# A recurrence on eight cores: GpSimd's first products in two instructions, its mask at the turn of the block, VectorE's first decay moved

## The chip, the cores and the metric

One Trainium2 chip, all 8 cores. Each core computes its own two of the 16 batches at the end, but runs the first part for all 16. The time is that of the device in microseconds for the slowest core.

## What is computed

A decoder of two layers. The first layer: attention with 16 heads of 64, a recurrence over 128 tokens against a context, and a gated sparse layer; the second: windowed attention, cross attention and a mixture of experts, each followed by a layer norm. The change is in the recurrence:

```
def step(W, x_t):                                  # W: (batch, out, in), one x_t of a token
    pre = jnp.einsum('boi,bi->bo', W, x_t)
    y_t = jax.nn.sigmoid(pre)
    dW = jnp.einsum('bo,bi->boi', y_t, x_t) - (y_t ** 2)[..., None] * W
    W_new = W + lr * dW                            # lr = 1/128
    return (W_new, y_t)
_, m_traj = lax.scan(step, W_init, jnp.swapaxes(X, 0, 1))
```

Each row of W is scaled by 1 - lr y² and x y is added, so the next tokens' `pre` follow from W_init's product, from earlier y and from the products of pairs of tokens (the Gram matrix). No W is formed.

## The kernel before

The output rows are on the 128 partitions, the 16 batches (B) along the free side. The 128 tokens go in NBLK = 16 blocks of C = 8. Block k uses buffers j = k % 2. Every engine has a function `slot(k, j)` with its work on block k, in the order in which it is issued; `blocks` calls it for k = 0 to 15. Engines meet by semaphores alone (`wait_ge`, `then_inc`), and each engine works its queue in order.

**A step s of a block.** ScalarE makes y from PN by a sigmoid (L938), then `sq` = lr y² (L943), then copies y into the coefficients CF (L944). VectorE scans (L1011) the next step's value from y and the block's table W[j] in PSUM, into PN; ScalarE's next sigmoid waits for that. Then VectorE scales what later steps hold (`decay`, L1003: near row s + 2, then the far rows), adds GpSimd's products of the pairs (near sum L1030, sum of the rest L1037), and decays the coefficients of the steps so far (`rec_CF`, s + 1 rows of 16 elements; the widths 16, 32, ... 128 tell the step). GpSimd makes those products `gt`, n = 6 - s rows of 16, when y is there (L776). Step 0 of a block also has the far sum L1026 of what earlier blocks give. Steps 6 and 7 have no products.

**The turn.** Behind step 7's decay of the coefficients TensorE transposes them (L847), ScalarE keeps the result (L933), TensorE multiplies it with the masked Gram tiles `gm` (L851 near, L852 rest), and VectorE adds `t0` (L984, L993 to L995), which starts the next block. VectorE's reciprocal (L989) gives `RA`, with which GpSimd scales the coefficients to U (L785); TensorE transposes U (L857), ScalarE keeps it (L949) for the products of blocks two and more further on.

**The mask.** TensorE makes Gram tiles (`grams`, L821), ScalarE copies them to `graw` (`keep_gram`, L913; `keep_gram(0)` in step 1 of block 0, `keep_gram(k + 1)` behind step 7 of block k), and GpSimd masks them into `gm` (L761), 384 wide for even numbers and 256 for odd. Before, `mask(k)` stands behind the last products of block k.

**The clock keepers.** In even blocks TensorE runs 8 products of no use (L139) behind each sigmoid of steps 4 to 7 (`beside_steps`), ahead of the turn's transpose in its queue.

Of the kernel before, what the change touches and what calls it, by code (L numbers as in the profile page):

```python
# [12 lines left out]
ALU = mybir.AluOpType  # L13
# [3 lines left out]
B, S, D = 16, 128, 128  # L17
CORES = 8
OWN = B // CORES
P = 128  # L20
# [18 lines left out]
C = 8  # L39
NBLK = S // C  # L40
# [13 lines left out]
def need(eng, sem, value):  # L54

    if value <= 0:
        return
    eng.wait_ge(sem, value)


def decoder_program(nc, a, out):
    with ExitStack() as ctx:
# [472 lines left out]
        def recurrence(XTt, YT, more_loads):  # L535
# [2 lines left out]
            (far_gram_ready, far_gram_kept, rp_ready, rpb_ready, gram_ready, gram_kept, masked_ready, prod_ready,  # L538
             gb_ready, gb_kept, far_ready, ct_ready, ct_kept, near_ready, t0_ready, u_ready, ut_ready, ut_kept,
             p_ready, pr_ready, y_ready, yt_ready, sq_ready, gt_ready, q_ready, qr_ready, rest_ready, cy_ready, fin_ready, ra_ready,  # L540
             zero_ready, next_ready, third_ready,
             c_loaded) = [s_(w) for w in (
                 "far_gram_ready far_gram_kept rp_ready rpb_ready gram_ready gram_kept masked_ready prod_ready "
                 "gb_ready gb_kept far_ready ct_ready ct_kept near_ready t0_ready u_ready ut_ready ut_kept "
                 "p_ready pr_ready y_ready yt_ready sq_ready gt_ready q_ready qr_ready rest_ready cy_ready fin_ready ra_ready "
                 "zero_ready next_ready third_ready "
                 "c_loaded").split()]
            g_stored = [s_(f"g_stored{i}") for i in range(2)]
            g_landed = [s_(f"g_landed{i}") for i in range(GRING)]
# [9 lines left out]
            with ExitStack() as scope:  # L559
# [14 lines left out]
                coefs = lambda j, rows: CF[:, j, rows, :]  # L574
                fresh = lambda j, rows: YC[:, j, rows, :, 2]
# [157 lines left out]
                gt = lsb("gt", [P, 2, C - 2, B])  # L733
# [17 lines left out]
                @block.gpsimd  # L751
                def _(pool):
                    def mask(g):
                        width = 3 - g % 2

                        pool.wait_ge(gram_kept, g + 1)
                        if g % 2 == 0:
                            need(pool, rp_ready, g // 2)
                        else:
                            need(pool, rpb_ready, g // 2 + 1)  # L760
                        nc.gpsimd.tensor_tensor(gm[g % 2][:], graw[g % 2][:], same[:].unsqueeze(1).to_broadcast([P, width, CB]),  # L761
                                                ALU.mult).then_inc(masked_ready, 1)

                    def slot(k, j):
                        for s in range(C - 2):
                            n = C - 2 - s

                            if s == 0 and k == 0:
                                pool.wait_ge(gb_kept, 1)
                            if s == 0 and k:  # L770
                                pool.wait_ge(g_landed[k % GRING], landed_by(k))
                            pairs = GW[:, k % GRING, s, s + 2:C, :] if k else \
                                GB[:, first[s]:first[s] + B * n].rearrange("p (t b) -> p t b", b=B)

                            pool.wait_ge(y_ready, C * k + s + 1)
                            nc.gpsimd.tensor_tensor(gt[:, s % 2, 0:n], pairs, fresh(j, s).unsqueeze(1).to_broadcast([P, n, B]),  # L776
                                                    ALU.mult).then_inc(gt_ready, 1)
                        if k < NBLK - 1:
                            mask(k)
                        if k < NBLK - 2:  # L780

                            pool.wait_ge(ra_ready, k + 1)
                            pool.wait_ge(cy_ready, C * k + C)
                            need(pool, ut_ready, k)
                            nc.gpsimd.tensor_tensor(U[:], coefs(j, slice(1, 1 + C)), RA[:].unsqueeze(1).to_broadcast([P, C, B]),  # L785
                                                    ALU.mult).then_inc(u_ready, 1)

                    blocks(pool, slot)

                @block.sync  # L790
# [169 lines left out]
                def _(dve):  # L960
# [4 lines left out]
                    def slot(k, j):  # L965
# [31 lines left out]
                        for s in range(C):  # L997
                            n = C - 2 - s
# [3 lines left out]
                            pair = C * k + s  # L1002
# [12 lines left out]
                            if n > 0:  # L1015
# [13 lines left out]
                                dve.wait_ge(gt_ready, (C - 2) * k + s + 1)  # L1029
                                nc.vector.tensor_tensor(both(s + 2), twice(row(s + 2)), twice(products[:, 0:1]),  # L1030
                                                        ALU.add).then_inc(pr_ready, 1)
                                if s == 0:
                                    dve.wait_ge(rest_ready, RESTS * k + 1)
                                    decay(rest(s + 3), rest(s + 3), n - 1).then_inc(qr_ready, 1)
                                if n > 1:
# [3 lines left out]
                            need(dve, cy_ready, pair)  # L1039
                            if s:  # L1040
                                dve.wait_ge(fin_ready, pair)
                                decay(coefs(j, slice(0, s + 1)), coefs(j, slice(0, s + 1)), s + 1).then_inc(fin_ready, 1)
                            else:
                                decay(coefs(j, slice(0, 1)), coefs(1 - j, slice(0, 1)), 1).then_inc(fin_ready, 1)

                    blocks(dve, slot)

# [776 lines left out]
```

## Time and profile before

| | us |
|---|---|
| median of 3 runs (548.24 to 548.54) | 548.26 |
| the profiled execution | 548.8 |
| its span, core 1, the longest of 8 (541.9 to 547.0) | 547.0 |
| TensorE, VectorE, ScalarE, GpSimd busy in the span | 457.6, 403.0, 384.6, 171.2 |

The span runs from the first to the last instruction of the slowest core. The rows of the trace further down are of core 1 where they name no other. A row of the timeline has the start in us from the start of the span, the duration in us, engine, line, operation, output <- inputs, the count of instructions merged, and in brackets the idle time of the engine ahead of it with what ended it. PE is TensorE, PEld its weight loads, DVE VectorE, ACT ScalarE, POOL GpSimd.

### The profile page before, as it was taken

The numbers are of one execution on the slowest core, as the hardware profiler recorded it, in microseconds if no ns is written. First come the engines' busy times: TensorE is split into PE (matmuls) and PEld (weight loads), VectorE is DVE, ScalarE is ACT, GpSimd is POOL, SyncE is SP. The second block draws the span as 40 slices with busy tenths as digits, with TensorE's granted clock in tenths as the row PEclk, the third lists the DMA queues.
The fourth block names the chain that finished last, engine by engine and source line by source line (L and its number), as shares of the span: only waits on it lengthen the run. The fifth ranks groups of instructions, "written<-read, shape, count | busy, mean of one in ns | idle before, by whom it ended". The sixth has DMA issues, their size and how long they took to land. (4 is left out here: it accounts for less than half of the span.)

```text
span 547.0 us, 10239 instructions; the slowest of 8 cores (541.9 to 547.0 us)
## 1 busy us (share of the span) xinstructions
PE 457.6 (84%) x2459; PEld 351.3 (64%) x2459; DVE 403.0 (74%) x1934; ACT 384.6 (70%) x1392; POOL 171.2 (31%) x260
## 2 busy tenths in 40 slices
PE   6999999999999999875557886788678189898895
PEld 3787888888888888654235664566454147465794
DVE  1689888999898989654587878778776965263665
ACT  1699999999999999741466666666645539282762
POOL 0135334443433323341234433334323750000000
PEclk8899999999999999997657776677589579698998
DMA  8760000000000000051311222122000000000000
GB/s 175 212 234 1 1 1 2 1 2 0 2 0 2 1 1 1 1 180 79 117 41 54 61 72 88 58 74 84 2 2 0 1 0 2 0 2 1 1 1 10
DMA packets 9123, 21.42 MB, mean 39 GB/s; under 512 B 2508, under 2 KB 5384, under 8 KB 8296
## 3 DMA queue, kind: packets, MB, share of 16 engines
q1 hardware_dynamic: 8984, 20.25, 12.4%
q10 hardware_dynamic: 80, 0.52, 0.4%
q8 instruction: 20, 0.33, 0.2%
q14 instruction: 39, 0.32, 0.2%
HBM read 19.79 MB, written 0.19 MB: 37 GB/s over the span
## 5 line engine op out<-in xcount | busy, mean ns | idle before, releaser
L241 POOL TENSOR_TENSOR a_P<-a_P,a_rl 128x512 f32<-128x512 f32 x64 | 66.6, 1040 | 123.0 <-DVE a_rl L485 123.0
L394 ACT ACTIVATE a_P<-a_E,a_least 128x128 f32<-128x128 f32 x256 | 99.9, 396 | 0.0
L492 DVE CUSTOM_DVE_ANT_0 a_E<-a_sp,causal 128x128 f32<-128x128 f32 x256 | 58.0, 283 | 0.5 <-PE a_sp L146 0.5
L938 ACT ACTIVATE rec_YC<-rec_PN 128x32 f32<-128x32 f32 x128 | 29.8, 233 | 37.2 <-DVE rec_PN L1011 21.2
L444 DVE TENSOR_TENSOR a_ZL<-a_zp,a_ZH 128x512 fp32r<-128x512 f32 x57 | 39.5, 693 | 17.3 <-ACT a_ZH L380 15.4
L776 POOL TENSOR_TENSOR rec_gt<-rec_GW,rec_YC 128x96 f32<-128x96 f32 (+2 forms) x90 | 32.2, 358 | 54.6 <-ACT rec_YC L938 53.3
L394 ACT ACTIVATION_READ_ACCUMULATOR a_P<-a_E,a_least 128x1 f32 x256 | 49.3, 192 | 0.0
L511 DVE TENSOR_TENSOR a_PTL<-a_tp,a_PTH 128x512 fp32r<-128x512 f32 x64 | 43.6, 682 | 3.2 <-ACT a_PTH L420 3.0
L523 DVE TENSOR_TENSOR a_OL<-a_op,a_OH 128x512 fp32r<-128x512 f32 x64 | 43.6, 681 | 1.0 <-ACT a_OH L426 1.0
L1003 DVE SCALAR_TENSOR_TENSOR rec_CF<-rec_sq,rec_CF 128x16 f32<-128x16 f32 (+7 forms) x128 | 37.1, 290 | 7.2 <-ACT rec_sq L943 6.1
L426 ACT CAST a_OH<-a_op 128x512 fp32r<-128x512 f32 x64 | 37.8, 590 | 6.0 <-PE a_op L146 3.0
L329 PE MATMUL a_tp<-ident,a_P 128*128 128x128 f32 x256 | 38.5, 273 | 0.7 <-POOL a_P L241 0.7
L420 ACT CAST a_PTH<-a_tp 128x512 fp32r<-128x512 f32 x64 | 37.9, 592 | 0.3 <-PE a_tp L329 0.3
L329 PEld LDWEIGHTS a_tp<-ident,a_P 128*128 128x128 f32 x256 | 31.7, 141 | 9.3 <-POOL a_P L241 1.5
L1011 DVE TENSOR_TENSOR_SCAN rec_PN<-rec_YC,rec_W 128x64 f32<-128x64 f32 x112 | 31.3, 279 | 4.0 <-ACT rec_YC L938 2.0
L380 ACT CAST a_ZH<-a_zp 128x512 fp32r<-128x512 f32 x57 | 33.4, 586 | 1.1 <-PE a_zp L146 1.0
L943 ACT ACTIVATE rec_sq<-rec_YC 128x16 f32<-128x16 f32 x128 | 29.5, 230 | 4.2
L1133 POOL TENSOR_TENSOR rstd<-rstd,half 128x4 f32<-128x4 f32 (+1 forms) x8 | 7.1, 889 | 76.6 <-DVE rstd L1589 65.8
L144 PE MATMUL a_op<-a_PTH,a_XSH 128*128 128x512 f32 x64 | 30.8, 481 | 0.3 <-DVE a_PTL L511 0.2
L139 PEld LDWEIGHTS rec_np<-still 128*128 128x128 bf16 x288 | 21.0, 113 | 13.1 <-DVE rec_W L1037 5.4
L139 PE MATMUL rec_np<-still 128*128 128x128 bf16 x288 | 24.2, 247 | 4.9 <-ACT rec_YC L938 2.7
L144 PE MATMUL a_sp<-a_ZH,a_XH 128*128 128x512 f32 x64 | 25.4, 397 | 0.7 <-DVE a_ZL L444 0.7
(333 smaller groups left out, 1342.9 us busy)
## 6 DMA issues: line engine op xcount, KB each, us to landing
rec_GW<-gstore SPq DMA_DIRECT2D x15, 512.0 KB, 4.3
DWT<-in_dwT SPq DMA_DIRECT2D x1, 1664.0 KB, 8.6
GP<-in_gpT SPq DMA_DIRECT2D x1, 1664.0 KB, 10.2
UP<-in_upT SPq DMA_DIRECT2D x1, 1664.0 KB, 13.6
CTXT<-in_ctxT SPq DMA_DIRECT2D x1, 1024.0 KB, 6.9
XT<-in_xT SPq DMA_DIRECT2D x1, 768.0 KB, 11.5
rec_UT<-rec_uTk SPq DMA_DIRECT2D x12, 64.0 KB
CTXT<-in_wk ACTq DMA_DIRECT2D x1, 512.0 KB, 6.2
```

The costliest lines, as they stand in the source:

```text
L139: nc.tensor.matmul(bank_ap, still[:, 0:P], still[:, 0:columns], start=True, stop=True)
L144: nc.tensor.matmul(out_ap, lh, rh, start=start, stop=False)
L241: nc.gpsimd.tensor_tensor(Pb[:, n % 3], Pb[:, n % 3], rl[:, n % 2, :].unsqueeze(2).to_broadcast([P, HU, S]), ALU.mult).then_inc(pn_ready, 1)
L329: ins = nc.tensor.transpose(tp[n % 2][:, h, :], Pb[:, n % 3, h, :], ident[:])
L394: ins = nc.scalar.activation(Pb[:, n % 3, h, :], Eb[:, n % 2, h, :], ACT.Exp, scale=-1.0, bias=least[:, n % 2, h:h + 1], accum_out=total[: ...
L420: nc.scalar.copy(PTH[:, n % 2], tp[n % 2][:]).then_inc(pth_ready, 1)
L426: nc.scalar.copy(OH[:, n // 4 % 2, :, n % 4, :], op[n % 2][:]).then_inc(oh_ready, 1)
L444: nc.vector.tensor_tensor(ZL[:, m // 4 % 2, m % 4], z_bank(m)[:], ZH[:, m // 4 % 2, m % 4].bitcast(F32), ALU.subtract).then_inc(zl_ready, 1)
L492: ins = nc.vector.tensor_tensor_reduce(Eb[:, n % 2, h, :], sp[n % 2][:, h, :], nmask[:], 1.0, MOST, ALU.add, ALU.min, accum_out=least[:, n ...
L511: nc.vector.tensor_tensor(PTL[:, n % 2], tp[n % 2][:], PTH[:, n % 2].bitcast(F32), ALU.subtract).then_inc(ptl_ready, 1)
L523: nc.vector.tensor_tensor(OL[:, n // 4 % 2, :, n % 4, :], op[n % 2][:], OH[:, n // 4 % 2, :, n % 4, :].bitcast(F32), ALU.subtract).then_in ...
L1003: decay = lambda to, src, m: nc.vector.scalar_tensor_tensor(to, square.to_broadcast([P, m, B]), 1.0, src, ALU.subtract, ALU.mult, reverse0 ...
```

## The change

GpSimd's products of step 0 become two instructions: first the near row alone, with a semaphore of its own (`near_gt_ready`), then the other rows. The mask of the next number is issued at the end of a block's slot ahead of the scaling of U, `mask(k + 1)` for k up to 13, and `mask(0)` at the head of block 0's slot. On VectorE, the near sum of step 0 waits for the near products alone; the coefficients' decay of step 0 comes ahead of the sum of the other products. The count of masks and their work are the same.

```
--- before.py
+++ after.py
@@ -538,12 +538,12 @@
             (far_gram_ready, far_gram_kept, rp_ready, rpb_ready, gram_ready, gram_kept, masked_ready, prod_ready,
              gb_ready, gb_kept, far_ready, ct_ready, ct_kept, near_ready, t0_ready, u_ready, ut_ready, ut_kept,
              p_ready, pr_ready, y_ready, yt_ready, sq_ready, gt_ready, q_ready, qr_ready, rest_ready, cy_ready, fin_ready, ra_ready,
-             zero_ready, next_ready, third_ready,
+             zero_ready, next_ready, third_ready, near_gt_ready,
              c_loaded) = [s_(w) for w in (
                  "far_gram_ready far_gram_kept rp_ready rpb_ready gram_ready gram_kept masked_ready prod_ready "
                  "gb_ready gb_kept far_ready ct_ready ct_kept near_ready t0_ready u_ready ut_ready ut_kept "
                  "p_ready pr_ready y_ready yt_ready sq_ready gt_ready q_ready qr_ready rest_ready cy_ready fin_ready ra_ready "
-                 "zero_ready next_ready third_ready "
+                 "zero_ready next_ready third_ready near_gt_ready "
                  "c_loaded").split()]
             g_stored = [s_(f"g_stored{i}") for i in range(2)]
             g_landed = [s_(f"g_landed{i}") for i in range(GRING)]
@@ -762,6 +762,8 @@
                                                 ALU.mult).then_inc(masked_ready, 1)
 
                     def slot(k, j):
+                        if k == 0:
+                            mask(0)
                         for s in range(C - 2):
                             n = C - 2 - s
 
@@ -773,11 +775,13 @@
                                 GB[:, first[s]:first[s] + B * n].rearrange("p (t b) -> p t b", b=B)
 
                             pool.wait_ge(y_ready, C * k + s + 1)
-                            nc.gpsimd.tensor_tensor(gt[:, s % 2, 0:n], pairs, fresh(j, s).unsqueeze(1).to_broadcast([P, n, B]),
+                            if s == 0:
+                                nc.gpsimd.tensor_tensor(gt[:, 0, 0:1], pairs[:, 0:1], fresh(j, 0).unsqueeze(1), ALU.mult).then_inc(near_gt_ready, 1)
+                            at = 1 if s == 0 else 0
+                            nc.gpsimd.tensor_tensor(gt[:, s % 2, at:n], pairs[:, at:n], fresh(j, s).unsqueeze(1).to_broadcast([P, n - at, B]),
                                                     ALU.mult).then_inc(gt_ready, 1)
-                        if k < NBLK - 1:
-                            mask(k)
                         if k < NBLK - 2:
+                            mask(k + 1)
 
                             pool.wait_ge(ra_ready, k + 1)
                             pool.wait_ge(cy_ready, C * k + C)
@@ -1026,22 +1030,28 @@
                                     nc.vector.tensor_tensor(rest(3), np_rest, t0[:, 3:C, :], ALU.add).then_inc(rest_ready, 1)
 
                                 dve.wait_ge(q_ready, (C - 2) * k + s + 1)
-                                dve.wait_ge(gt_ready, (C - 2) * k + s + 1)
+                                if s == 0:
+                                    dve.wait_ge(near_gt_ready, k + 1)
+                                else:
+                                    dve.wait_ge(gt_ready, (C - 2) * k + s + 1)
                                 nc.vector.tensor_tensor(both(s + 2), twice(row(s + 2)), twice(products[:, 0:1]),
                                                         ALU.add).then_inc(pr_ready, 1)
                                 if s == 0:
                                     dve.wait_ge(rest_ready, RESTS * k + 1)
                                     decay(rest(s + 3), rest(s + 3), n - 1).then_inc(qr_ready, 1)
+                                if s == 0:
+                                    need(dve, cy_ready, pair)
+                                    decay(coefs(j, slice(0, 1)), coefs(1 - j, slice(0, 1)), 1).then_inc(fin_ready, 1)
+
+                                    dve.wait_ge(gt_ready, (C - 2) * k + 1)
                                 if n > 1:
                                     dve.wait_ge(qr_ready, (C - 3) * k + s + 1)
                                     nc.vector.tensor_tensor(rest(s + 3), rest(s + 3), products[:, 1:n], ALU.add).then_inc(rest_ready, 1)
 
-                            need(dve, cy_ready, pair)
                             if s:
+                                dve.wait_ge(cy_ready, pair)
                                 dve.wait_ge(fin_ready, pair)
                                 decay(coefs(j, slice(0, s + 1)), coefs(j, slice(0, s + 1)), s + 1).then_inc(fin_ready, 1)
-                            else:
-                                decay(coefs(j, slice(0, 1)), coefs(1 - j, slice(0, 1)), 1).then_inc(fin_ready, 1)
 
                     blocks(dve, slot)
 
```

## Rows read from the trace of the kernel before

**Rows 1.** The list of cores: span and mean granted TensorE clock.

```profile
core 1: 547.0 us, clock 0.863
...
core 6: 542.1 us, clock 0.868
```

**Rows 2.** The scans to block 15's first, cores 1, 6: duration ns, first, last start.

```profile
L1011 DVE TENSOR_TENSOR_SCAN rec_PN<-rec_YC,rec_W x106: 272/280/288, 264.7 to 395.8; 128x64 f32<-128x64 f32 x106
...
L1011 DVE TENSOR_TENSOR_SCAN rec_PN<-rec_YC,rec_W x106: 272/278/288, 261.4 to 393.3; 128x64 f32<-128x64 f32 x106
```

**Rows 3.** Groups of instructions in the recurrence: busy us, mean ns, idle before.

```profile
L1003 DVE SCALAR_TENSOR_TENSOR rec_CF<-rec_sq,rec_CF 128x96 f32<-128x96 f32 x15 | 9.0, 597 | 0.1
...
L1003 DVE SCALAR_TENSOR_TENSOR rec_CF<-rec_sq,rec_CF 128x32 f32<-128x32 f32 x15 | 5.3, 354 | 0.0
...
L1003 DVE SCALAR_TENSOR_TENSOR rec_CF<-rec_sq,rec_CF 128x112 f32<-128x112 f32 x15 | 4.1, 276 | 0.0
...
L776 POOL TENSOR_TENSOR rec_gt<-rec_GW,rec_YC 128x16 f32<-128x16 f32 x14 | 3.9, 277 | 6.3 <-ACT rec_YC L938 6.3
```

**Rows 4.** Timeline of block 2, step 5: start us, duration us.

```profile
287.02 0.28 DVE L1011 TENSOR_TENSOR_SCAN rec_PN<-rec_YC,rec_W 128x64 f32<-128x64 f32 x1
...
287.15 0.99 POOL L761 TENSOR_TENSOR rec_gm<-rec_graw,rec_same 128x384 f32<-128x384 f32 x1
...
287.52 0.74 DVE L1003 SCALAR_TENSOR_TENSOR rec_CF<-rec_sq,rec_CF 128x96 f32<-128x96 f32 x1
...
288.18 0.27 DVE L1011 TENSOR_TENSOR_SCAN rec_PN<-rec_YC,rec_W 128x64 f32<-128x64 f32 x1
```

**Rows 5.** Timeline of block 15, step 5: two scans.

```profile
400.52 0.28 DVE L1011 TENSOR_TENSOR_SCAN rec_PN<-rec_YC,rec_W 128x64 f32<-128x64 f32 x1
...
401.22 0.29 DVE L1011 TENSOR_TENSOR_SCAN rec_PN<-rec_YC,rec_W 128x64 f32<-128x64 f32 x1
```

**Rows 6.** Timeline of block 3, step 0, to the scan of step 1.

```profile
291.30 0.45 POOL L776 TENSOR_TENSOR rec_gt<-rec_GW,rec_YC 128x96 f32<-128x96 f32 x1 [0.91 <-ACT rec_YC L938]
...
291.54 0.24 DVE L1026 TENSOR_TENSOR rec_W<-rec_np,rec_t 128x80 f32<-128x80 f32 x1
...
291.85 0.20 DVE L1030 TENSOR_TENSOR rec_W<-rec_W,rec_gt 128x32 f32<-128x32 f32 x1
...
291.96 0.23 DVE L1003 SCALAR_TENSOR_TENSOR rec_W<-rec_sq,rec_W 128x80 f32<-128x80 f32 x1
...
292.23 0.25 DVE L1037 TENSOR_TENSOR rec_W<-rec_W,rec_gt 128x80 f32<-128x80 f32 x1
...
292.39 0.17 DVE L1003 SCALAR_TENSOR_TENSOR rec_CF<-rec_sq,rec_CF 128x16 f32<-128x16 f32 x1
...
292.47 0.28 DVE L1011 TENSOR_TENSOR_SCAN rec_PN<-rec_YC,rec_W 128x64 f32<-128x64 f32 x1
```

**Rows 7.** Timeline of the turn from block 3 to block 4.

```profile
297.31 0.47 ACT L913 COPY rec_graw<-rec_gp 128x384 f32<-128x384 f32 x1
...
298.24 0.46 POOL L785 TENSOR_TENSOR rec_U<-rec_CF,rec_RA 128x128 f32<-128x128 f32 x1 [1.78 <-DVE rec_RA L989]
...
299.39 0.19 DVE L993 TENSOR_TENSOR rec_PN<-rec_ctp,rec_t 128x16 f32<-128x16 f32 x1 [1.23 <-PE rec_ctp L851]
```

**Rows 8.** Timeline of block 0: the near sum and the gram copy.

```profile
265.38 0.20 DVE L1030 TENSOR_TENSOR rec_W<-rec_W,rec_gt 128x32 f32<-128x32 f32 x1 [0.21 <-POOL rec_gt L776]
...
265.68 0.48 ACT L913 COPY rec_graw<-rec_gp 128x384 f32<-128x384 f32 x1
```

**Rows 9.** Clock keepers in blocks 2, 14 (busy, clock), and the loads behind.

```profile
286.50:289.40 2.90, 2.86 (x32) 2.55 (x31) 0.71 0.37 131
...
390.70:394.30 3.60, 3.48 (x32) 3.25 (x32) 0.55 0.02 5
...
289.42 0.14 PEld L847 LDWEIGHTS rec_ctp<-ident,rec_CF 128*128 128x128 f32 x1 [0.20 <-DVE rec_CF L1003]
...
393.99 0.14 PEld L847 LDWEIGHTS rec_ctp<-ident,rec_CF 128*128 128x128 f32 x1
```

More of the change, by code:

```diff
@@ L540, in recurrence @@
              p_ready, pr_ready, y_ready, yt_ready, sq_ready, gt_ready, q_ready, qr_ready, rest_ready, cy_ready, fin_ready, ra_ready,
-             zero_ready, next_ready, third_ready,
+             zero_ready, next_ready, third_ready, near_gt_ready,
              c_loaded) = [s_(w) for w in (
@@ L545, in recurrence @@
                  "p_ready pr_ready y_ready yt_ready sq_ready gt_ready q_ready qr_ready rest_ready cy_ready fin_ready ra_ready "
-                 "zero_ready next_ready third_ready "
+                 "zero_ready next_ready third_ready near_gt_ready "
                  "c_loaded").split()]
@@ L764, in slot @@
                     def slot(k, j):
+                        if k == 0:
+                            mask(0)
                         for s in range(C - 2):
@@ L775, in slot @@
                             pool.wait_ge(y_ready, C * k + s + 1)
-                            nc.gpsimd.tensor_tensor(gt[:, s % 2, 0:n], pairs, fresh(j, s).unsqueeze(1).to_broadcast([P, n, B]),
+                            if s == 0:
+                                nc.gpsimd.tensor_tensor(gt[:, 0, 0:1], pairs[:, 0:1], fresh(j, 0).unsqueeze(1), ALU.mult).then_inc(near_gt_ready, 1)
+                            at = 1 if s == 0 else 0
+                            nc.gpsimd.tensor_tensor(gt[:, s % 2, at:n], pairs[:, at:n], fresh(j, s).unsqueeze(1).to_broadcast([P, n - at, B]),
                                                     ALU.mult).then_inc(gt_ready, 1)
-                        if k < NBLK - 1:
-                            mask(k)
                         if k < NBLK - 2:
+                            mask(k + 1)
                             pool.wait_ge(ra_ready, k + 1)
@@ L1028, in slot @@
                                 dve.wait_ge(q_ready, (C - 2) * k + s + 1)
-                                dve.wait_ge(gt_ready, (C - 2) * k + s + 1)
+                                if s == 0:
+                                    dve.wait_ge(near_gt_ready, k + 1)
+                                else:
+                                    dve.wait_ge(gt_ready, (C - 2) * k + s + 1)
                                 nc.vector.tensor_tensor(both(s + 2), twice(row(s + 2)), twice(products[:, 0:1]),
@@ L1034, in slot @@
                                     decay(rest(s + 3), rest(s + 3), n - 1).then_inc(qr_ready, 1)
+                                if s == 0:
+                                    need(dve, cy_ready, pair)
+                                    decay(coefs(j, slice(0, 1)), coefs(1 - j, slice(0, 1)), 1).then_inc(fin_ready, 1)
+                                    dve.wait_ge(gt_ready, (C - 2) * k + 1)
                                 if n > 1:
@@ L1037, in slot @@
                                     nc.vector.tensor_tensor(rest(s + 3), rest(s + 3), products[:, 1:n], ALU.add).then_inc(rest_ready, 1)
-                            need(dve, cy_ready, pair)
                             if s:
+                                dve.wait_ge(cy_ready, pair)
                                 dve.wait_ge(fin_ready, pair)
                                 decay(coefs(j, slice(0, s + 1)), coefs(j, slice(0, s + 1)), s + 1).then_inc(fin_ready, 1)
-                            else:
-                                decay(coefs(j, slice(0, 1)), coefs(1 - j, slice(0, 1)), 1).then_inc(fin_ready, 1)
                     blocks(dve, slot)
```

## The prediction, made before the changed kernel was timed

> **What bounds the kernel now.** I read three stages off the profile: attention, the recurrence, and the stages of a core's own batches. The change touches the recurrence alone. The list of cores says which core sets the time, core 1 with 547.0 us [rows 1]; the line of the scans says that its recurrence runs from 264.7 to the last block's first scan at 395.8, 131.1 us for 15 blocks of 8 steps and their turns, 8.7 us each [rows 2]. The grouped lines of that stretch, with shapes kept apart, are read next, for an instruction that takes longer than its neighbours in width. No engine is full there. Each step is a chain: ScalarE's sigmoid, VectorE's scan, the next sigmoid; and VectorE has four or five other instructions in order between two scans. So a microsecond held on VectorE between two scans is a microsecond of the kernel, and so is one between the last step of a block and the first of the next (the turn).
>
> Two such holds are in the trace. First, the coefficients' decay of step 5 (L1003, 96 wide) takes 597 ns in the mean, while the wider one of step 6 (112) takes 276 [rows 3]. The timeline of one step 5 shows why: GpSimd's mask runs from 287.15 for 0.99 us, to 288.14; the decay starts at 287.52 and ends 0.12 us behind the mask; the next scan is at 288.18, 1.16 us after the one before [rows 4]. Block 15 has no mask; there the same two scans stand 0.70 us apart [rows 5]. This decay reads both inputs from SBUF, as both of the mask's are. The 32-wide decay of step 1 does the same beside a product (354 ns, longer than 276 for 112) [rows 3]. Second, in step 0 the scan of step 1 starts at 292.47 although VectorE was waiting for no sigmoid: ahead of it are the far sum (L1026), the near sum (L1030), the far decay, the sum of products (L1037) and the coefficients' decay [rows 6].
>
> **The change part by part.** *Mask out of step 5.* 15 masks. Undisturbed, a 96-wide decay lies between its neighbours, I take 0.255 us; 15 x (0.597 - 0.255) = 5.1 us come off VectorE [rows 3]. The scan distances give as much in the block shown (1.16 - 0.70 = 0.46 [rows 4, 5]). Bounds: all 5.1, or nothing where something else is late next (below).
>
> *Mask into the turn.* It now waits for the gram copy that ScalarE makes in the turn: 297.31 + 0.47 = 297.78 in the block shown. It then runs some 0.99 to 298.85 (0.08 for the hand-over), and the scaling (L785, 0.46), which ran at 298.24, ends at 299.31 instead of 298.70 [rows 4, 7]. Who waits: TensorE's transpose of U, in the trace behind the near products, whose first result VectorE takes at 299.39; GpSimd's product of step 0, which waits for the sigmoid behind that. Both stay covered, so I cost it at nothing. If the cover failed, it would be the scaling's delay, at most 0.6 us in each of 14 turns, 8.5 us. VectorE's work under the mask in the turn is the product of t0, in PSUM on one side, and the reciprocal with one SBUF input. The trace shows neither beside GpSimd. If both were held to the mask's end (298.85), the sums from 299.39 would still find VectorE free.
>
> *Mask of block 0 ahead of its first products.* This is a price. The mask needs the gram copy, 265.68 + 0.48 = 266.16. With 0.08, the mask's 0.99 and a 16-wide product of 0.28 the near product is there at 267.5, and the near sum at 267.6 instead of 265.38: +2.2 us once [rows 3, 4, 8]. ScalarE's copy waits for nothing behind it (its sigmoid of step 1 comes from the scan of step 0), so nothing locks. Bounds: 2.0 (mask shortened, some of step 0 hidden) and 2.4 (the second part and a held decay behind it).
>
> *Products of step 0 in two.* The near one ends at 291.30 + 0.28 = 291.58 instead of 291.75; the near sum can go at about 291.70, when VectorE has issued the far sum of 291.54, 0.15 earlier than 291.85. The far decay follows at 291.82, as the far sum ends at 291.78, and is done at 292.06. GpSimd's second part (80 wide, about 0.40) starts before the first has ended, near 291.54, and ends at 291.94; step 1's product starts there, 0.1 later than now, needed only after the next scan [rows 3, 6].
>
> *Decay ahead of the sum of products.* It would issue at about 291.97. Undisturbed, the sum of products goes at 292.09 (the far decay's end and hand-over) and the scan 0.16 later: 292.25 instead of 292.47, 0.22 us a block. But this decay has two SBUF inputs, and from 291.90 on GpSimd has step 1's product, until 292.30. By what the mask did [rows 4] the decay waits for the end of it. It then starts at some 292.16 (the decay of [rows 4] ended at 288.26, so by its 0.255 it began 0.13 ahead of the mask's recorded end), the sum at 292.24, the scan at 292.40: 0.07 to 0.08 us a block. Nearest row: the 32-wide decay beside a product, which is held [rows 3]. I take 0.08 x 15 = 1.2 us; bounds 0 and 0.22 x 15 = 3.3. The Trainium skill ("SBUF — State Buffer", Who interferes with whom) says that a VectorE instruction with two SBUF inputs contends with a GpSimd one that reads SBUF, and that the one issued first keeps the port for its whole length. By that rule, which the trace agrees with, the move of the decay loses its race and the sum is the one I take; if it were wrong, the 3.3.
>
> *What is late next.* In blocks 2, 4, ... 14 TensorE has 32 clock keepers (8 behind each sigmoid of steps 4 to 7) ahead of the turn's transpose. In block 2 they are busy for 2.86 us at a mean granted clock of 0.71 (a mix of 0.5 and 1, of 1.2 and 2.4 GHz), and the weight load of the transpose waited 0.20 us for the coefficients. I add 0.1 for a wait ahead of the last eight: of the 0.55 us that block 2 gains (0.47 and 0.08) some 0.3 passes. In block 14, at 0.55, they take 3.48 us, and the transpose's load at 393.99 names no wait: little passes [rows 9]. The blocks between lie, as I take it, on the side of block 2. Given back, my estimate: 0.25, 0.15, 0.05, 0.25, 0.25, 0.2 and 0.15 for the seven blocks, 1.3 us; bounds 0 and 7 x 0.55 = 3.9.
>
> **Sum.** +2.2 - 5.1 - 1.2 + 1.3 = -2.8 us. The profiled execution took 548.8 us (span 547.0 and 1.8 around it): 546.0. It lies 0.5 above the median of the three runs, 548.26, from which I forecast 545.5.
>
> **The rivals.** (a) *The moved decay wins the port.* Another 2.1 us: 543.4. For it: the margin by which it loses, 0.07 us, is worked out from recorded starts, and GpSimd may take the port later than its record begins. Against: the 32-wide decay in step 1 meets a product in the same way and is held in the mean [rows 3].
> (b) *The clock falls otherwise in the later stages.* From the last block's first scan to the end core 1 takes 547.0 - 395.8 = 151.2 us, core 6 542.1 - 393.3 = 148.8 with the same work [rows 1, 2]. A recurrence that ends at another moment may give core 1 such a course; other cores then set the time, and about 1.2 us more are won: 544.3.
> (c) *TensorE takes the gain of even blocks.* The keepers are the bound in all seven: 3.9 given back instead of 1.3, 548.1, no measurable change.
> (d) *Slower: the keepers at the low clock.* They start on TensorE's own work, not on VectorE's, so they don't come sooner with shorter blocks. If the clock rises only after them in blocks 2 to 12, they last 3.48 as in block 14, 0.6 longer than 2.86 [rows 9], and the transpose comes 0.6 later than now instead of 0.55 earlier. Six blocks: the 3.3 won there, less the 1.15 given back, turn into +3.6: -2.8 + 2.15 + 3.6 = +3.0, 551.2. Each such block costs 0.96 against the forecast, so three make the gain nothing and a fourth the kernel slower. For it: block 14 has it now. Against: in block 2 the clock rose under the keepers, 0.71 and not 0.55 [rows 9].
> (e) *The change does not do what it says*: the decay of step 5 stays at 0.6 us since something else holds it. Then only +2.2 - 1.2 = +1.0: 549.3. Block 15 speaks against it.
>
> **Chances.** Forecast 0.52, its own range 544.5 to 546.7; (a) 0.14, (b) 0.10, (c) 0.13, (d) 0.07, (e) 0.04. The range for all but 2 in 10 is 542.6 to 548.6: it takes in (a), (b) and (c). Runs of this kernel tell a change from none at about 0.2%, 1.1 us. Faster by more: forecast, (a), (b): 0.76. Within: (c) and half of (e): 0.14. Slower: 0.10.
>
> **What the changed profile would show.** The 96-wide decay at about 0.25 us and scans 0.70 apart in step 5 of every block; a near sum at about 2.8 us behind the first scan in block 0, not 0.65; masks in the turns, with the scaling right behind and the near sums of the turn no later behind the coefficients' end than now; step 0 at about 1.19 us between scans instead of 1.27 (1.05 if (a)), with the 16-wide decay lengthened to 0.3 us or more; even blocks in which TensorE's transpose follows the keepers without a wait. I am wrong if the turn grows, if VectorE's t0 or reciprocal under the mask delays TensorE's transpose, or if the keepers' time goes up.

## The result

The changed kernel ran at 546.95 us (median of 16 runs) beside 548.4 us for the kernel before on the same chip (16 runs). The ratio, taken over executions in the fast state alone (one of the changed kernel's, 553.69 us, was in the slow one), is 0.9961, with a 95% interval of 0.9946 to 0.9976. That is 2.1 us less (1.3 to 3.0); the 1.45 us between the two medians lie in the same interval. The forecast was 2.8 less, 545.5, in a range of 542.6 to 548.6.

The profiled execution took 545.9 us. The list of cores (span, mean granted clock) no longer has core 1 as the longest, but core 5:

```profile
core 0: 538.2 us, clock 0.874
core 1: 542.4 us, clock 0.859
...
core 5: 544.1 us, clock 0.844
core 6: 540.3 us, clock 0.865
```

The scans up to block 15's first (durations in ns, then the start of the first and the last), of core 5 and of core 0:

```profile
L1015 DVE TENSOR_TENSOR_SCAN rec_PN<-rec_YC,rec_W x106: 269/280/289, 262.0 to 393.1; 128x64 f32<-128x64 f32 x106
```

```profile
L1015 DVE TENSOR_TENSOR_SCAN rec_PN<-rec_YC,rec_W x106: 269/278/288, 259.3 to 387.2; 128x64 f32<-128x64 f32 x106
```

The same instructions take 131.1 us on core 5, as long as before on core 1 [rows 2], and 127.9 on core 0. Before, the eight cores lay between 131.0 and 131.9. So the change wins 3.2 us on core 0 and none on core 5 (131.0 before), which sets the time here. The two profiled executions differ ahead of the recurrence too, in a stage that the change does not touch: the first scan is at 259.4 to 264.7 us on the eight cores before, and at 259.3 to 262.0 after. Of the 2.9 us between the two longest spans (547.0 on core 1, 544.1 on core 5) 2.7 lie there. One execution of each kernel can therefore not say how the slowest core came by its 2.1 us; what the change does is read from the recurrence of all eight cores. The grouped lines of core 5's recurrence, with shapes apart, show that the change does what it says on this core too:

```profile
L761 POOL TENSOR_TENSOR rec_gm<-rec_graw,rec_same 128x384 f32<-128x384 f32 x8 | 8.0, 997 | 31.4 <-ACT rec_graw L917 25.3 <-PE rec_rp L900 6.1
L1007 DVE SCALAR_TENSOR_TENSOR rec_CF<-rec_sq,rec_CF 128x32 f32<-128x32 f32 x15 | 4.7, 316 | 0.0
L1007 DVE SCALAR_TENSOR_TENSOR rec_CF<-rec_sq,rec_CF 128x16 f32<-128x16 f32 x15 | 4.4, 290 | 0.0
L1007 DVE SCALAR_TENSOR_TENSOR rec_CF<-rec_sq,rec_CF 128x112 f32<-128x112 f32 x15 | 3.9, 260 | 0.0
...
L1007 DVE SCALAR_TENSOR_TENSOR rec_CF<-rec_sq,rec_CF 128x96 f32<-128x96 f32 x15 | 3.7, 248 | 0.0
```

The decay of step 5 (96 wide) is at 248 ns, from 597 [rows 3]. That of step 0 (16 wide) is at 290, where it took 0.17 us before [rows 6]. The masks wait for ScalarE's gram copy as planned, and also for a product of TensorE (L900), which the prediction did not name.

Step 0 of block 3 on core 5's timeline, the same place as [rows 6] (the first scan is at 290.43):

```profile
290.54 0.23 POOL L779 TENSOR_TENSOR rec_gt<-rec_GW,rec_YC 128x16 f32<-128x16 f32 x1 [1.73 <-ACT rec_YC L942]
...
290.73 0.75 POOL L781 TENSOR_TENSOR rec_gt<-rec_GW,rec_YC 128x80 f32<-128x80 f32 x2
...
290.94 0.19 DVE L1037 TENSOR_TENSOR rec_W<-rec_W,rec_gt 128x32 f32<-128x32 f32 x1
...
291.22 0.28 DVE L1007 SCALAR_TENSOR_TENSOR rec_CF<-rec_sq,rec_CF 128x16 f32<-128x16 f32 x1
...
291.43 0.24 DVE L1049 TENSOR_TENSOR rec_W<-rec_W,rec_gt 128x80 f32<-128x80 f32 x1
...
291.58 0.27 DVE L1015 TENSOR_TENSOR_SCAN rec_PN<-rec_YC,rec_W 128x64 f32<-128x64 f32 x1
```

The scan of step 1 comes 1.15 us behind the first instead of 1.27. The moved decay starts at 291.22 and ends at 291.50, with step 1's product (the second of the two merged from 290.73, over at 291.48). In block 0 the near sum waited for the mask and the near product:

```profile
264.82 0.20 DVE L1037 TENSOR_TENSOR rec_W<-rec_W,rec_gt 128x32 f32<-128x32 f32 x1 [2.35 <-POOL rec_gt L779]
```

Where core 5 loses it again is the turn of the even blocks. Block 2's turn on core 5:

```profile
287.24 0.36 ACT L917 COPY rec_graw<-rec_gp 128x256 f32<-128x256 f32 x1
287.31 0.29 DVE L1007 SCALAR_TENSOR_TENSOR rec_CF<-rec_sq,rec_CF 128x128 f32<-128x128 f32 x1 [0.44 <-ACT rec_sq L947]
...
287.68 0.73 POOL L761 TENSOR_TENSOR rec_gm<-rec_graw,rec_same 128x256 f32<-128x256 f32 x1 [1.79 <-ACT rec_graw L917]
...
287.85 0.24 DVE L993 RECIPROCAL rec_RA<-rec_CF 128x16 f32<-128x16 f32 x1
...
288.36 0.46 POOL L789 TENSOR_TENSOR rec_U<-rec_CF,rec_RA 128x128 f32<-128x128 f32 x1
...
288.72 0.28 PE L851 MATMUL rec_ctp<-ident,rec_CF 128*128 128x128 f32 x1
...
289.95 0.19 DVE L997 TENSOR_TENSOR rec_PN<-rec_ctp,rec_t 128x16 f32<-128x16 f32 x1 [1.86 <-PE rec_ctp L855]
```

The coefficients are decayed at 287.60, and TensorE transposes them only at 288.72, 1.12 us later: it was still at its clock keepers. The same place on core 0, where the coefficients end at 284.81 and the transpose follows at once:

```profile
284.52 0.29 DVE L1007 SCALAR_TENSOR_TENSOR rec_CF<-rec_sq,rec_CF 128x128 f32<-128x128 f32 x1 [0.44 <-ACT rec_sq L947]
...
284.87 0.33 PE L851 MATMUL rec_ctp<-ident,rec_CF 128*128 128x128 f32 x1
```

The view by stretches gives the 32 keepers of block 2 (length of the stretch, TensorE's busy time, that of its weight loads, granted clock; the last two columns are of the DMA), core 5 of the changed kernel first, then its core 0, then core 5 of the kernel before:

```profile
285.00:288.90 3.90, 3.52 (x32) 3.36 (x32) 0.53 0.58 141
```

```profile
282.30:285.50 3.20, 2.20 (x32) 1.85 (x31) 0.94 0.38 131
```

```profile
285.20:288.90 3.70, 2.87 (x32) 2.53 (x31) 0.77 0.29 101
```

At a granted clock of 0.94 (nearly all at 2.4 GHz) they take 2.20 us, at 0.53 (nearly all at 1.2 GHz) 3.52, and in the changed kernel their first starts 3.92 us behind the block's first scan on both cores. From the coefficients' end to the transpose it is 0.06 us where TensorE is free. On core 5 it is 1.12, 0.94, 0.48, 0.51, 0.62, 0.80 and 0.44 us in blocks 2, 4, ... 14, on core 0 0.06 to 0.10 in the first four and 0.43, 0.71 and 0.40 in the last three. Before, core 5 had 0.06 in six of them and 0.17 in block 14. The scaling and the mask in the turn cost nothing: both are over at 288.82, ahead of the sums at 289.95, and the odd turns, whose mask is the wider one, take 3.40 us where they took 3.39 (but for block 13's, below).

The starts of all scans give a balance. A table of it, worked out for each kernel from the traces of all eight cores: recurrence = from the first scan to block 15's first, mean and range; even, odd = the sums of the seven turns behind blocks 2 to 14 and behind blocks 1 to 13 (from the last scan to the next first), means; block 0 = its first two scans' distance; steps 0, 1, 2 and 5 = the distance behind that step's scan, medians of blocks 1 to 14, for step 5 the mean of blocks 0 to 14. Each row is of one execution, but for the ratio. In us.

| kernel | recurrence | even | odd | block 0 | 0 | 1 | 2 | 5 | ratio to before (95%) |
|---|---|---|---|---|---|---|---|---|---|
| before | 131.35 (131.0 to 131.9) | 21.50 | 24.05 | 1.27 | 1.27 | 0.95 | 0.73 | 1.04 | 1 |
| changed | 129.01 (127.9 to 131.1) | 23.30 | 23.80 | 3.49 | 1.15 | 0.94 | 0.73 | 0.70 | 0.9961 (0.9946 to 0.9976) |
| mask_moved | 131.18 (129.8 to 132.4) | 23.80 | 24.16 | 3.62 | 1.27 | 0.95 | 0.73 | 0.71 | 0.9970 (0.9952 to 0.9988) |
| step0_only | 130.45 (130.2 to 130.8) | 21.62 | 23.71 | 1.15 | 1.15 | 0.94 | 0.73 | 1.00 | 0.9964 (0.9948 to 0.9981) |
| split_only | 131.06 (129.1 to 132.2) | 24.39 | 23.81 | 3.48 | 1.22 | 0.95 | 0.73 | 0.70 | one execution, 550.37 us |
| decay_only | 130.46 (129.0 to 132.1) | 24.20 | 24.15 | 3.53 | 1.19 | 0.94 | 0.73 | 0.71 | one execution, 548.88 us |
| mask_twice | 134.24 (134.0 to 134.4) | 23.59 | 24.32 | 1.27 | 1.27 | 0.94 | 0.73 | 1.04 | one execution, 550.45 us |
| mask0_behind | 127.71 (126.2 to 128.5) | 23.93 | 23.81 | 1.15 | 1.15 | 0.94 | 0.73 | 0.73 | 0.9914 (0.9888 to 0.9941) |
| keepers_4 | 133.38 (131.5 to 135.2) | 22.20 | 29.47 | 3.49 | 1.15 | 0.94 | 0.73 | 0.70 | 1.0022 (0.9996 to 1.0048) |
| keepers_none | 138.68 (138.5 to 138.8) | 23.56 | 33.80 | 3.49 | 1.15 | 0.94 | 0.74 | 0.70 | 1.0140 (1.0116 to 1.0164) |
| late_keepers_6 | 125.89 (125.8 to 126.0) | 21.71 | 24.21 | 1.15 | 1.15 | 0.94 | 0.73 | 0.73 | 0.9888 (0.9871 to 0.9904) |
| keepers_turn | 125.51 (125.3 to 126.0) | 21.77 | 23.80 | 1.15 | 1.15 | 0.94 | 0.73 | 0.73 | 0.9887 (0.9863 to 0.9910) |
| first_to_port | 125.32 (125.2 to 125.5) | 21.65 | 23.79 | 1.15 | 1.15 | 0.75 | 0.92 | 0.73 | 0.9865 (0.9832 to 0.9899) |
| both_first | 123.68 (123.2 to 124.1) | 21.86 | 23.81 | 1.15 | 1.15 | 0.75 | 0.75 | 0.73 | 0.9813 (0.9787 to 0.9840) |

From before to changed the mean recurrence goes down by 2.34 us: +2.22 in block 0, -1.7 in step 0 of blocks 1 to 14, -5.1 in step 5, -0.25 in the odd turns (block 13's alone, from 3.74 to 3.40, for which no run shows a cause), +1.80 in the even ones, and +0.7 in stops of some 0.3 us that VectorE makes in single steps (0.70 us in sum before, 1.40 after, in steps 0 to 4 of blocks 1 to 14). The rest is under 0.1.

Three kernels have no ratio, and one execution is too little for one: the kernel before ran at 546.16 to 550.52 us beside split_only and decay_only. They are read by their scans alone.

### The profile page after: what moved, and what is told of

It is laid out like the page before. It is cut to its first block and busy times, and to the rows that moved or that the text cites. A ratio compares the mean times of both kernels' runs of the same rounds, so it can differ in the third digit from the quotient of the medians.

```text
span 544.1 us, 10271 instructions; the slowest of 8 cores (538.2 to 544.1 us)
## 1 busy us (share of the span) xinstructions
PE 468.5 (86%) x2459; PEld 365.6 (67%) x2459; DVE 397.1 (73%) x1934; ACT 384.5 (71%) x1392; POOL 172.8 (32%) x276
## 5 line engine op out<-in xcount | busy, mean ns | idle before, releaser
L781 POOL TENSOR_TENSOR rec_gt<-rec_GW,rec_YC 128x80 f32<-128x80 f32 (+2 forms) x90 | 30.9, 351 | 32.5 <-ACT rec_YC L942 32.5
L1007 DVE SCALAR_TENSOR_TENSOR rec_CF<-rec_sq,rec_CF 128x16 f32<-128x16 f32 (+7 forms) x128 | 32.9, 257 | 7.3 <-ACT rec_sq L947 7.1
L139 PEld LDWEIGHTS rec_np<-still 128*128 128x128 bf16 x288 | 27.5, 137 | 8.3 <-issue 4.2
L896 PEld LDWEIGHTS rec_rp<-rec_GF,rec_UT 128*128 128x128 f32 x192 | 32.9, 269 | 0.0
L896 PE MATMUL rec_rp<-rec_GF,rec_UT 128*128 128x16 f32 x192 | 32.9, 319 | 0.0
```

Of the source, the lines that this page charges most:

```text
L139: nc.tensor.matmul(bank_ap, still[:, 0:P], still[:, 0:columns], start=True, stop=True)
L896: ins = nc.tensor.matmul(rp[:, b, :], UT[:, b, :], GF[:, C * k + C:C * k + 3 * C, b], start=False, stop=False, skip_group_check=True)
```

## The experiments

### The halves of the change

**mask_moved**: the kernel before with the masks' new places alone.

```
 def slot(k, j):
+    if k == 0:
+        mask(0)
...
-    if k < NBLK - 1:
-        mask(k)
     if k < NBLK - 2:
+        mask(k + 1)
```

> The kernel before with the masks' new places alone (mask 0 ahead of the first products of block 0, the others at the turn); step 0 as before. Theory 1 (the sum of the prediction): scans of step 5 go from 1.16 and 0.89 us to 0.70 in every block, block 0's step 0 from 1.27 to about 3.45, step 0 elsewhere stays 1.27, and the whole is 0 to 2 us faster than before, some 1 us slower than the full change. Theory 2 (the step 0 edits bring the gain): scans of step 5 shorten, but the turns lengthen by as much, and the whole is 1 to 3 us slower than before.

**step0_only**: the changed kernel with the masks where they were.

```
-    if k == 0:
-        mask(0)
...
+    if k < NBLK - 1:
+        mask(k)
     if k < NBLK - 2:
-        mask(k + 1)
```

> The changed kernel with every mask behind the last products of its block, as before; the two products of step 0 and the moved decay stay. Theory 1 (the terms add up): step 0 at 1.15 us between scans in blocks 0 to 15 (1.27 before), step 5 at 1.16 and 0.89 as before; 0.12 x 16 = 1.9 us are won, some of it lost again in turns whose transpose waits for the clock keepers: 1 to 2 us faster than before. Theory 2 (only the masks bring anything): the gain of step 0 is taken back in the turns, no change.

Measured 0.9970 and 0.9964: each half alone is faster by 0.3 to 0.4%, and both together by 0.4% (0.9961). Whether the two gains add up in the time is not shown: their sum is 0.66%, and each of the three ratios is known to some 0.17%. The scans show both halves at full size in every kernel that has them: step 5 at 0.70, step 0 at 1.15.

For mask_moved Theory 1 holds in the steps and in the time, but the turns lengthened too, as Theory 2 had it: the masks alone pay 2.35 us in block 0 and 2.3 in the even turns for the 4.9 of step 5, and the mean recurrence is 0.2 us shorter.

step0_only leaves the even turns as they were (21.62). Its steps win 1.8 us in the 15 blocks counted, and yet its recurrence is only 0.9 shorter, since the stops of VectorE take 2.46 us there, 1.8 more than before. One of them shows what a stop can do when the mask is still in step 5. Block 6, step 4, on core 1:

```profile
320.79 0.99 POOL L761 TENSOR_TENSOR rec_gm<-rec_graw,rec_same 128x384 f32<-128x384 f32 x1
320.87 1.00 DVE L1006 SCALAR_TENSOR_TENSOR rec_CF<-rec_sq,rec_CF 128x80 f32<-128x80 f32 x1 [0.22 <-issue]
```

VectorE stops for 0.22 us ahead of step 4's decay, the mask starts first, and the decay takes 1.00 us and not 0.24. In the changed kernel the same step has the stop (0.3 us) and no hold, as the mask is no longer there.

### The two edits of step 0

**split_only**: the coefficients' decay of step 0 behind the sum of products again.

```
     if s == 0:
-        need(dve, cy_ready, pair)
-        decay(coefs(j, slice(0, 1)), coefs(1 - j, slice(0, 1)), 1).then_inc(fin_ready, 1)
         dve.wait_ge(gt_ready, (C - 2) * k + 1)
...
     if s:
         ...
+    else:
+        decay(coefs(j, slice(0, 1)), coefs(1 - j, slice(0, 1)), 1).then_inc(fin_ready, 1)
```

> The changed kernel with the coefficients' decay of step 0 where it was, behind the sum of products; the two instructions on GpSimd and the masks' places stay. Theory 1 (the moved decay is held by step 1's product, so its move earns little): step 0 between 1.13 and 1.16 us between scans, as in the changed kernel (1.15). Theory 2 (the move earns its 0.08 in spite of the hold): step 0 at 1.20 to 1.24.

**decay_only**: one instruction for the products, the decay moved.

```
-    if s == 0:
-        nc.gpsimd.tensor_tensor(gt[:, 0, 0:1], pairs[:, 0:1], ...).then_inc(near_gt_ready, 1)
-    at = 1 if s == 0 else 0
+    at = 0
```

> The changed kernel with the products of step 0 in one instruction and the decay moved. Theory 1 (the far decay's end is what the sum waits for, so the decay fits into that wait): step 0 at 1.19 us, 0.08 under the 1.27 of before. Theory 2 (the split alone brings the gain): 1.27.

Step 0 goes from 1.27 to 1.22 by the split alone, to 1.19 by the decay's move alone, and to 1.15 by both: 0.05 and 0.08 that add up to within 0.01. The distances of eight cores agree. For the split Theory 2 was right: the move earns its part in spite of the hold. For the decay Theory 1 was: it stands in a wait that VectorE had anyway, for the far decay's end.

### Does GpSimd's instruction hold the decay?

**mask_twice**: the kernel before with a second mask of the same width behind each, into a tile that nothing reads.

```
 nc.gpsimd.tensor_tensor(gm[g % 2][:], graw[g % 2][:], same..., ALU.mult).then_inc(masked_ready, 1)
+need(pool, spare_ready, g - 1)
+nc.gpsimd.tensor_tensor(spare[:, g % 2, 0:width], graw[g % 2][:], same..., ALU.mult).then_inc(spare_ready, 1)
```

ScalarE's gram copy waits for the second mask here, where it waited for the first.

> The kernel before with a second mask of the same width behind each, into a spare tile. Theory 1 (an instruction of GpSimd holds a decay until it ends, and VectorE gets in between two): step 5 stays at 1.16 and 0.89 us between scans, the decay of step 6 is held by the second mask instead, to the second mask's end. Theory 2 (GpSimd goes on holding over back-to-back instructions): the decay of step 5 lasts until the second mask ends, step 5 at 2.1 and 1.6 us. Theory 3 (VectorE is slowed by something else than the mask): no change in either.

The grouped lines of core 1 (96 wide is step 5, 112 step 6):

```profile
L1008 DVE SCALAR_TENSOR_TENSOR rec_CF<-rec_sq,rec_CF 128x112 f32<-128x112 f32 x15 | 10.9, 728 | 0.0
L1008 DVE SCALAR_TENSOR_TENSOR rec_CF<-rec_sq,rec_CF 128x96 f32<-128x96 f32 x15 | 9.0, 597 | 0.1
```

and block 2 on its timeline:

```profile
286.61 0.99 POOL L763 TENSOR_TENSOR rec_gm<-rec_graw,rec_same 128x384 f32<-128x384 f32 x1
286.97 0.74 DVE L1008 SCALAR_TENSOR_TENSOR rec_CF<-rec_sq,rec_CF 128x96 f32<-128x96 f32 x1
287.56 1.01 POOL L766 TENSOR_TENSOR rec_spare<-rec_graw,rec_same 128x384 f32<-128x384 f32 x1
287.64 0.27 DVE L1016 TENSOR_TENSOR_SCAN rec_PN<-rec_YC,rec_W 128x64 f32<-128x64 f32 x1
```

Theory 1. The 96-wide decay is at 597 ns to the nanosecond as before [rows 3]: it waits for the mask under way and for no more, although the second mask's record begins 0.15 us ahead of the decay's end. The 112-wide one goes from 276 to 728 ns, held by the second mask. So a waiting VectorE instruction got in between two instructions of GpSimd.

### What the clock keepers take and give

**keepers_none** and **keepers_4**: the changed kernel with none, or 4 instead of 8, behind steps 4 to 7 of the even blocks.

```
-                                beside_steps(k, range(4, C))
+                                pass                               # keepers_none
+                                beside_steps(k, range(4, C), 4)    # keepers_4
```

> The changed kernel without the clock keepers of the even blocks (those of block 15 stay). Theory 1 (they hold up the turn's transpose when they run at the low clock): the turns of even blocks, 3.24 to 4.02 us from the last scan to the next block's first, all become those of the odd ones, 3.40, on every core; cores whose clock was late gain 1 to 2 us and the slowest core is 1 to 2 us faster than the changed kernel, so 3 to 4 faster than before. Theory 2 (they earn more than they cost): the turns become 3.40 too, but the cores that had 3.0 lose, the slowest core gains nothing, and the whole is equal to the changed kernel or slower.

> The changed kernel with 4 clock keepers behind each of steps 4 to 7 of the even blocks instead of 8. Theory 1 (backlog): 16 keepers at the low clock are over by 5.7 us behind the block's first scan, ahead of the coefficients at 6.2, so no transpose waits for them and the turns of even blocks are 3.0 (high clock) to 3.4 (low) on every core; 1.5 to 3 us faster than the changed kernel. Theory 2: the wait is not the keepers' but that of other work on TensorE; the turns stay 3.24 to 4.0 and the time that of the changed kernel.

Measured 1.0140 and 1.0022 (0.9996 to 1.0048): the first 1.4% slower than the kernel before, the second not to be told from it, and both slower than the changed kernel's 0.9961, by 1.8% and 0.6%. For the time Theory 1 missed in both. The even turns did what Theory 1 said in both: none above 3.45 us, 22.20 in sum with 4. But the expectations did not name the place of the loss. It is in the odd turns, 33.80 and 29.47 instead of 23.80. The lines of keepers_none on core 1 (the far products' weight loads, and the waits):

```profile
L896 PEld LDWEIGHTS rec_rp<-rec_GF,rec_UT 128*128 128x128 f32 x192 | 42.3, 334 | 0.0
```

```profile
DVE rec_t L988 <- PE rec_rp L900: 12.6, 6, 2.3
```

and those of the changed kernel on core 1:

```profile
L896 PEld LDWEIGHTS rec_rp<-rec_GF,rec_UT 128*128 128x128 f32 x192 | 26.1, 220 | 0.0
```

```profile
DVE rec_t L988 <- PE rec_rp L900: 0.4, 1, 0.4
```

The 32 far products of block 3, by stretches, in keepers_none and in the changed kernel (granted clock 0.50 and 1.00):

```profile
290.20:297.50 7.30, 6.86 (x32) 7.05 (x32) 0.50 0.01 3
```

```profile
288.90:292.90 4.00, 3.70 (x32) 3.72 (x32) 1.00 0.01 2
```

Without keepers the far products of the odd blocks run at the low clock, 334 ns a load instead of 220, and VectorE then waits 12.6 us in six turns for rec_rp, not 0.4. So the keepers pay in the next block for what they cost in their own.

**mask0_behind**: the changed kernel with mask 0 behind the last products of block 0.

```
-    if k == 0:
-        mask(0)
     for s in range(C - 2):
...
+    if k == 0:
+        mask(0)
     if k < NBLK - 2:
         mask(k + 1)
```

> The changed kernel with mask 0 behind the last products of block 0, as it was before, the other masks at the turn. Theory 1: block 0's step 0 goes from 3.49 us back to 1.15, its step 5 from 0.69 to 1.16: 1.9 us faster than the changed kernel, 4 faster than before. Theory 2: the time won in block 0 is lost in later turns of even blocks where TensorE's clock keepers are the bound: less than 1 us faster than the changed kernel.

Ratio 0.9914 (0.9888 to 0.9941), 0.47% under the changed kernel's 0.9961, 2.6 us. Block 0 is at 1.15 again and its step 5 back at 1.16. Theory 1, and a third of Theory 2: the mean recurrence falls by 1.3 us (1.9 less in block 0, 0.6 more in the even turns), and no core is as late as core 5 was (126.2 to 128.5). The other half of the 2.6 us is not in these scans.

**late_keepers_6** and **keepers_turn** build on it: 6 keepers instead of 8; and no keepers behind step 7 but 4 behind the turn's transpose.

```
+                                beside_steps(k, range(4, C), 6)    # late_keepers_6
```

```
-                                beside_steps(k, range(4, C))
+                                beside_steps(k, range(4, C - 1))
...
     nc.tensor.transpose(ctp, ...).then_inc(ct_ready, 1)
+    if j and k > 1:
+        keep_clock(np1[:], 4, D)
     pe.wait_ge(masked_ready, k)
```

> The changed kernel with mask 0 behind the last products of block 0 and 6 clock keepers instead of 8 behind each of steps 4 to 7 of the even blocks. Theory 1 (a backlog of keepers, and odd blocks that need the high clock): 24 keepers end 0.9 us earlier at the low clock, the turns of even blocks fall from 22.4 to 24.7 us in sum to about 21.5; if the clock still reaches 1 in the odd blocks' far products, 0.5 to 2 us faster than with 8. Theory 2 (the clock is lost with fewer): the turns of odd blocks grow from 23.8 us in sum by several us, as with 4 keepers, and the whole is slower than with 8.

> The changed kernel with mask 0 behind the last products of block 0, no clock keepers behind step 7 of the even blocks, and 4 behind the turn's transpose, where TensorE waits for ScalarE's copy. Theory 1: the transpose of even turns no longer waits for keepers, the clock holds, and the sum of the even turns falls to about 21.5 us: 1 to 2 us faster than with all 8 ahead of it. Theory 2: the 4 keepers delay the near product instead, or the clock is lost in the odd blocks: the same or slower.

Ratios 0.9888 (0.9871 to 0.9904) and 0.9887 (0.9863 to 0.9910), whose intervals still meet that of mask0_behind; the scans tell them apart. Both take the backlog away, with the masks still in the turns: even turns 21.71 and 21.77 (23.93), the mean recurrence 1.8 and 2.2 us shorter and within 0.7 us on all cores. With 6 the clock begins to be lost in some odd blocks (24.21), as Theory 2 feared, by 0.4 us only. Theory 1 for both. So it is the keepers that lengthen the even turns, and not the masks.

### Who issues first

**first_to_port** puts the 32-wide decay of step 1 ahead of the sum of products in keepers_turn, **both_first** also the 48-wide one of step 2.

```
+    if s == 1:                      # both_first: if s in (1, 2)
+        dve.wait_ge(cy_ready, pair)
+        dve.wait_ge(fin_ready, pair)
+        decay(coefs(j, slice(0, 2)), coefs(j, slice(0, 2)), 2).then_inc(fin_ready, 1)   # both_first: s + 1 rows
     if n > 1:
...
-    if s:
+    if s > 1:                       # both_first: if s > 2
```

> The kernel with mask 0 behind block 0's products and 4 clock keepers behind the turn's transpose in place of those of step 7, and now also the 32-wide decay of step 1 ahead of the sum of products, so that VectorE issues it before GpSimd's product of step 2 begins (it came 0.03 us behind it and was held). Theory 1 (whoever issues first keeps the port): step 1 falls from 0.95 to about 0.73 us between scans, the decay from 350 to 180 ns, and the sum over 16 blocks is 3 us, of which the clock keepers' backlog may take a part; 1 to 3 us faster than without it. Theory 2 (the hold comes from elsewhere, or GpSimd's product is then late for step 2): step 1 stays at 0.95, or step 2 grows by what step 1 loses.

> The kernel before this one in the series (mask 0 behind, 4 keepers in the turn, the decay of step 1 ahead of the sum of products), with the 48-wide decay of step 2 ahead of its sum too. In the last run step 1 fell from 0.95 to 0.745 us between scans, and step 2 rose from 0.73 to 0.914, its decay lengthened from 198 to 343 ns. Theory 1 (the hold is a race for the port in each step, won by the first to issue): step 1 at 0.745 and step 2 at about 0.73, 0.18 x 16 = 2.9 us less in the recurrence, 1 to 3 us of it left in the whole. Theory 2 (the race passes to the next step each time it is won): step 3 rises from 0.73 to about 0.9 and nothing is won.

The decays of core 1, first in first_to_port, then in both_first:

```profile
L1009 DVE SCALAR_TENSOR_TENSOR rec_CF<-rec_sq,rec_CF 128x48 f32<-128x48 f32 x15 | 5.1, 343 | 0.0
...
L1009 DVE SCALAR_TENSOR_TENSOR rec_CF<-rec_sq,rec_CF 128x32 f32<-128x32 f32 x15 | 2.8, 188 | 0.0
```

```profile
L1009 DVE SCALAR_TENSOR_TENSOR rec_CF<-rec_sq,rec_CF 128x48 f32<-128x48 f32 x15 | 3.0, 198 | 0.0
L1009 DVE SCALAR_TENSOR_TENSOR rec_CF<-rec_sq,rec_CF 128x32 f32<-128x32 f32 x15 | 2.8, 190 | 0.0
```

In first_to_port the 32-wide decay falls from 317 (core 1 of keepers_turn) to 188 ns and step 1 from 0.94 to 0.75, but step 2 rises from 0.73 to 0.92: Theory 2's second half, the race was passed on. The recurrence is 0.2 us shorter, and the ratio (0.9865, 0.9832 to 0.9899) is not to be told from that of keepers_turn. In both_first the 48-wide one is free as well and the race ends there: step 2 is at 0.75, step 3 goes from 0.73 to 0.75 and no further, and the recurrence is 1.6 us shorter. Theory 1. 0.9813 (0.9787 to 0.9840) is the lowest ratio of all, 1.9% under the kernel before. Its interval does not meet that of keepers_turn; it touches that of first_to_port.

## Why the forecast held, and where it was off

- *Mask out of step 5*, 5.1 us: measured (1.04 - 0.70) x 15 = 5.1. By mask_moved and mask_twice the mechanism is shown, not only seen beside it.
- *Mask into the turn*, nothing: right. VectorE's reciprocal under the mask took 0.24 us as without it. The prediction named a turn that grows as a sign that it is wrong. The even turns did grow, but with the keepers cut to 6 or moved they fell back to 21.7 with the masks in place. A wait that I had not named is there (masks for TensorE's L900), and the turn's sums were not later for it.
- *Mask of block 0*, +2.2: measured 3.49 - 1.27 = 2.22.
- *Step 0*, 1.2 us, 0.08 a block: it was 0.12, 1.7 us in blocks 1 to 14. The moved decay was held, at 290 ns, so rival (a) fell: its end is that of step 1's product. I had the near sum right, 0.51 us behind the first scan; the sum of products came 1.00 behind it, not 1.05, since GpSimd's second instruction starts 0.19 behind the first (290.73 after 290.54) and not 0.24. The Trainium skill ("SBUF — State Buffer", Who interferes with whom) has the rule that the one issued first holds the port for the whole instruction. mask_twice (597 and 728 ns), first_to_port (188 ns for 317) and both_first (198 for 343) agree with it.
- *What is late next*, +1.3: this is the term that was mis-sized. In the mean over the cores the even turns took 1.8 us, but 4.1 on core 5 (25.29 against 21.17 before) and 3.0 on core 1, and the slowest core is what is timed. I read the keepers' slack from core 1 alone and in two blocks, 2 and 14, and took the others to lie on the side of block 2. Cores 4, 6 and 7 of the same trace had their transpose of block 2 0.45 to 0.55 us behind the coefficients, core 1 0.06: on them no slack was left there. With shorter blocks the rise of the clock came elsewhere in the block, on each core at its own place. The backlog was the mechanism that I named, its size depends on the core's clock, and I had put the case of the low clock into rival (d) for six blocks alike; on core 5 blocks 2 and 4 were such (turns of 4.02 and 3.85 us, 3.01 and 3.07 before; keepers of 3.52 us in block 2), the later ones lay between (3.37 to 3.71).
- *Not foreseen*: stops of VectorE of some 0.3 us, for which the trace names no wait ("issue"), in five steps instead of three; 0.7 us. Their cause stays open. They stand at the same blocks and steps on all eight cores, and at other steps in the kernel before, so they belong to the program and not to chance.
- Rival (b) did not come: from block 15's first scan to the end all cores take 151.0 to 151.1 us, where three had 148.8 to 149.7 before. In step0_only, keepers_turn and both_first it ranges from 148.5 to 152.6. It can move a core's time by more than the change does, and no experiment was made on it. (c) and (d) both came in part. (e) fell.

In the mean of the cores the recurrence came within half a microsecond of the sum (-2.34 for -2.8), and that is in part luck: the stops (+0.7) and the keepers (+0.5) stand against step 0 (-0.5) and block 13's turn (-0.25). The time, that of the slowest core, came out at -2.1. That cores with the keepers' backlog set it fits the clocks: in 12 of the 15 executions behind the ratio the longest core has a mean granted clock of 0.844 to 0.847, like core 5 above. How much of the 2.1 us each term made on that core is not shown.

Among the chances, (c) and half of (e) make 0.15 and slower 0.09, where the prediction has 0.14 and 0.10.

## What to carry to other kernels

An in-order queue that holds filler work ahead of a critical instruction has a slack of its own: before shortening the chain beside it, ask on every core what the filler takes at the low clock, for the gain ends there. Look for an instruction whose mean is out of line with its neighbours in width; between VectorE and GpSimd a swap of two independent instructions that makes VectorE's two-input one start first can take the hold away (0.2 us a step here). Follow the swap to the next step, where the same race may be waiting.

## What the runs showed of the hardware

- The hold lasts for GpSimd's instruction under way: 597 ns for a 96-wide decay beside one mask and beside two in a row; and the reciprocal, which has one SBUF input, takes 0.24 us under a mask (287.85 above) and took 242 ns in the mean of the 14 of the kernel before, which had no mask there.
- GpSimd's 16-wide product takes 0.23 us and the next instruction starts 0.19 us behind its start, so that cutting one product in two cost it less than I had reckoned.
- Fewer filler products on TensorE made the kernel slower by up to 1.4%, through a stage that lies a block further on: 334 ns a weight load against 220, at a granted clock of 0.50 in block 3 against 1.00.
